# Split loads, separate statistics steps and fewer causal scores in a fused attention and windowed MLP kernel on eight cores

### Which function is being tuned?

```python
def reference(x, Wqkv, Wout, head_scales, head_dirs, ffn...):      # x: (4, 512, 128)
    xn = layernorm(x)
    return x + attn(xn) + ffn(xn)

def attn(x):                                # 8 heads of 16, causal over 512 tokens
    q, k, v = heads(x @ Wqkv)
    s = q @ k.T / sqrt(16) + head_scales * (q[:3] . dirs)(k[:3] . dirs)
    return softmax(where(causal, s, -inf)) @ v @ Wout

def ffn(x):                                 # two layers
    for l in range(2):
        h = shift_token(x)                  # the upper 64 features come from the token before
        q, k, v = split(h @ wqkv[l])        # 8 heads of 64
        q, k = rotary_xpos(l2norm(q) * q_scale[l], l2norm(k) * k_scale[l])
        x = x + local_attention(q, k, v) @ wo[l]     # windows of 64 tokens, and the window before
        h = layernorm(shift_token(x)) * ln_g[l] + ln_b[l]
        a, g = split(h @ w1[l] + b1[l])
        x = x + (a * gelu(g)) @ w2[l] + b2[l]
    return x
```

### What does the change do?

It does five things. (1) The first load holds only the first tile of x and the identity matrix (128 KB); the other three tiles follow after the q and k weights, which come in one transfer. The rotary factors come in two loads, those of the first tile and the rest, and so do the steps that build the tables from them. The other constants are loaded later. (2) The statistics of x are steps of ORDER (stat 0, stat 1) of their own. (3) In the causal branch the queries of tile 1 meet only keys 128 to 255 in mmax (one unit of four heads by 128 in place of two of two heads by 256), and the keys of tile 0 meet only queries from 320 on (two units of two heads by 192 in place of four of one head by 320); a further row of the stacked operands puts -1e30 on the rest. The mpv sums take the keys in the order 1, 0, 2, 3. (4) The half-tile of layer 1 (packed) makes scores of 64 keys in place of 128, with its exponentials, weights and sums. (5) ORDER is another one: the fillers "warm 0 12" stand behind the first qkv, and most steps move. The filler operand is 128 wide and read with a broadcast.

```diff
-KMAX = KPAD + 1
+KMAX = KPAD + 2
...
 def max_units(g):
     h = GH * g
     return ([([h + i], 3) for i in range(4)] + [([h + i], 2) for i in range(4)]
-            + [([h, h + 1], 1), ([h + 2, h + 3], 1)])
+            + [([h, h + 1, h + 2, h + 3], 1)])
+
+
+def max_keys(I):
+
+    return slice(0 if I > TILE0 else P, P * (I + 1))
 
 
 def exp_units(g):
     h = GH * g
-    return ([([h + i], 0) for i in range(4)] + [([h + i], 1) for i in range(4)]
+    return ([([h + i], 1) for i in range(4)] + [([h, h + 1], 0), ([h + 2, h + 3], 0)]
             + [([h, h + 1], 2), ([h + 2, h + 3], 2), ([h, h + 1, h + 2, h + 3], 3)])
 
 
 def first_query(J):
 
-    return max(PAD, P * J)
-
-
-NMU, NEU = 10, 11
+
+    return OWN if J == 0 else max(PAD, P * J)
+
+
+NMU, NEU = 9, 9
 NPM = 8
-UNITS_OF_J = [range(0, 4), range(4, 8), range(8, 10), range(10, 11)]
+
+KEYS_IN_TURN = (1, 0, 2, 3)
+UNITS_OF_TURN = [range(0, 4), range(4, 6), range(6, 8), range(8, 9)]
 
 
 
 
 
 ORDER = """
-warm 0 12, put 0 0, xn 0, warm 1 4, xT 0, xn 1, xT 1, geo, qkv 0 0, xcopy 0, xcopy 1, sums 0, qkv 0 1, mqkv 0,
-clear, rot 0 0, put 1 0, log 0, qkv 0 2, put 0 1, put 0 2, tables 0, get 0 0, rot 0 1, mqkv 1, newton 0,
-add 0 0, get 1 0, qkv 1 0, qkv 1 1, put 1 1, norm 0 0, mqkv 2, warm 2 5, qkv 1 2, split 0, rot 1 0, norm 0 1,
-norm 1 0, qkv 2 0, add 0 1*, warm 3 4, log 1, rot 1 1, sums 1, v 0, put 1 2, norm 1 1, qkv 2 1, get 0 1,
...
+clear, put 0 0, stat 0, put 1 0, warm 1 4, xn 0, get 0 0, xT 0, qkv 0 0, warm 0 12, stat 1, xcopy 0,
+tables 0 0, geo, put 0 1, xn 1, rot 0 0, xcopy 1, xT 1, qkv 0 1, rot 0 1, add 0 0, warm 2 5, sums 0, log 0,
+get 1 0, add 0 1*, tables 0 1, newton 0, qkv 0 2, mqkv 0, put 0 2, qkv 1 0, norm 0 0, split 0, rot 1 0, mqkv 1,
+qkv 1 1, get 0 1, put 1 1, norm 0 1, warm 3 4, rot 1 1, v 0, add 1 0, norm 1 0, sums 1, ropeT 0 0, qkv 1 2,
+add 1 1*, ropeT 0 1, get 0 2, newton 1, add 2 0, log 1, rot 2 0, qkv 2 0, put 1 2, split 1, norm 1 1*, mqkv 2,
+qkv 2 1, rot 2 1, score 0 1, v 1, add 2 1, ropeT 1 0, get 1 1, ropeT 1 1, sums 2, exp 0 1, weights 0 1*,
+qkv 2 2, score 1 0, get 1 2, warm 4 2, newton 2, bias 0, score 1 1, wT 0 1*, v 2, log 2, exp 1 0, warm 5 5,
+weights 1 0, weights 1 1, exp 1 1, norm 2 0, norm 2 1, pv 0, ropeT 2 0, ropeT 2 1*, wT 1 0, wT 1 1, score 2 0,
...
+    stack_rows = np.ones((KM - KPAD + 1, MH, T), np.float32)
+    stack_rows[:2] = 0
+    stack_rows[1, :, :P] = NEG
+    stack_rows[-1, :, OWN:] = 0
...
+        def rope_tables(eng, l, which):
+
+
             for j, lo, hi, at in ((0, 0, FD, 0), (1, 0, 32, 32), (1, 32, FD, 0)):
-                eng.tensor_tensor(
-                    rt[:, l, :, i0:, :].rearrange("p (w j) t d -> p w j t d", j=2)[:, :, j, :, lo:hi],
-                    rp[:, :, i0:, :].rearrange("p (w j) t d -> p w j t d", j=2)[:, :, j, :, lo:hi],
-                    qs[:, l, :, at:at + hi - lo].rearrange("p w (a d) -> p w a d", a=1)
-                    .to_broadcast([P, 2, NTW - i0, hi - lo]), ALU.mult).then_inc(s_tab, 1)
-                if l:
-                    eng.wait_ge(s_packed, 16)
+                if l and not which:
                     eng.tensor_tensor(rt[:, l, j, 0, lo:hi], pk[:, j, lo:hi], pk[:, 2, at:at + hi - lo], ALU.mult)\
                         .then_inc(s_tab, 1)
+                    continue
+                ts = slice(1, NTW) if which else slice(0, 1)
+                eng.tensor_tensor(
+                    rt[:, l, :, ts, :].rearrange("p (w j) t d -> p w j t d", j=2)[:, :, j, :, lo:hi],
+                    rps[which].rearrange("p (w j) t d -> p w j t d", j=2)[:, :, j, :, lo:hi],
+                    qs[l][:, :, at:at + hi - lo].rearrange("p w (a d) -> p w a d", a=1)
+                    .to_broadcast([P, 2, ts.stop - ts.start, hi - lo]), ALU.mult).then_inc(s_tab, 1)
+
+        def keys_of(n):
+
+
+            return slice(WIN if packed(n) else 0, P)
+
+        def score_of(at):
+
+            wd = P - keys_of(at[0]).start
+            return bank(("score",) + tuple(at), 0)[:, 0:NP * wd].rearrange("p (c j) -> p c j", c=NP)
...
+            sp.dma_start(xid[:, :, :], x_first).then_inc(s_first, 16)
+            sp.dma_start(Wf[:, 0, 0:2 * INNER], wqkv[0, :, 0:2 * INNER]).then_inc(s_wf[0], 16)
             sp.dma_start(xtok[:, :, :], x).then_inc(s_x, 16)
-            sp.dma_start(cf[:, :, :], consts).then_inc(s_first, 16)
-            for w in range(2):
-                sp.dma_start(Wf[:, 0, INNER * w:INNER * (w + 1)], wqkv[0, :, INNER * w:INNER * (w + 1)])\
-                    .then_inc(s_wf[w], 16)
             sp.dma_start(sm[:, :], small).then_inc(s_small, 16)
+            sp.dma_start(rqa[:, :], rope_first).then_inc(s_rope, 16)
             sp.dma_start(Wm[:, :], Wqkv).then_inc(s_main, 16)
-            sp.dma_start(rq[:, :], rope).then_inc(s_rope, 16)
-            sp.dma_start(Wf[:, 0, 2 * INNER:3 * INNER], wqkv[0, :, 2 * INNER:3 * INNER]).then_inc(s_wf[2], 16)
+            sp.dma_start(Wf[:, 0, 2 * INNER:3 * INNER], wqkv[0, :, 2 * INNER:3 * INNER]).then_inc(s_wf[1], 16)
+            sp.dma_start(rqb[:, :], rope).then_inc(s_rope_rest, 16)
             sp.dma_start(cb[:, :, :].bitcast(U16), masks).then_inc(s_masks, 16)
-
-            sp.dma_start(stk[KPAD:KM, :, :].bitcast(U16), stack_rows).then_inc(s_rows_in, 16)
-            sp.dma_start(stq[KPAD:KMAX, :, :].bitcast(U16), stack_rows[1:2, :, C0:T]).then_inc(s_rows_in, 16)
+            sp.dma_start(cf[:, :, :], consts).then_inc(s_consts, 16)
+
+            sp.dma_start(stk[KPAD:KM, :, :].bitcast(U16), stack_rows[0:KM - KPAD]).then_inc(s_rows_in, 16)
+            sp.dma_start(stq[KPAD:KMAX, :, :].bitcast(U16), stack_rows[KM - KPAD - 1:, :, C0:T]).then_inc(s_rows_in, 16)
...
-            dve.wait_ge(s_x, 16)
-            for g in range(len(X_TILES)):
-                for t in X_TILES[g]:
-                    dve.bn_stats(bst[:, t, :], xtok[:, t, :]).then_inc(s_st, 1)
-                slots_before = x_slots(g).start
-                for k, t in enumerate(X_TILES[g]):
-                    dve.wait_ge(s_st, slots_before + len(X_TILES[g]))
-                    dve.bn_aggr(bag[:, slots_before + k, :], bst[:, t, :]).then_inc(s_ag, 1)
-                dve.wait_ge(s_ag, x_slots(g).stop)
-                dve.tensor_scalar(vpe[:, x_slots(g)], bag[:, x_slots(g), 1], EPS, None, ALU.add).then_inc(s_vpe, 1)
...
+                if kind == "stat":
+                    g = st[1]
+                    dve.wait_ge((s_first, s_x)[g], 16)
+                    for t in X_TILES[g]:
+                        dve.bn_stats(bst[:, t, :], x_tile(t)).then_inc(s_st, 1)
+                    slots_before = x_slots(g).start
+                    for k, t in enumerate(X_TILES[g]):
+                        dve.wait_ge(s_st, slots_before + len(X_TILES[g]))
+                        dve.bn_aggr(bag[:, slots_before + k, :], bst[:, t, :]).then_inc(s_ag, 1)
+                    dve.wait_ge(s_ag, x_slots(g).stop)
+                    dve.tensor_scalar(vpe[:, x_slots(g)], bag[:, x_slots(g), 1], EPS, None, ALU.add).then_inc(s_vpe, 1)
+                elif kind == "xn":
                     g = st[1]
                     dve.wait_ge(s_rsx, g + 1)
                     for k, t in zip(range(NT)[x_slots(g)], X_TILES[g]):
-                        dve.tensor_scalar(xn[:, t, :], xtok[:, t, :], bag[:, k, 0:1], rsx[:, k:k + 1],
+                        dve.tensor_scalar(xn[:, t, :], x_tile(t), bag[:, k, 0:1], rsx[:, k:k + 1],
                                           ALU.subtract, ALU.mult).then_inc(s_xn, 1)
...
-                        mm(acc[:, :], spin[:, 0:P], spin[:, :])
+                        mm(acc[:, :], spin[:, :], spin[:, 0:1].to_broadcast([P, 512]))
...
-                    mm(o, identb, cb[:, m:m + 1, :].to_broadcast([P, NP, P]), True, False)
+                    if packed(n):
+                        o = o[:, 0:NP * WIN]
+                        mm(o, identb, cb[:, WIN1:WIN1 + 1, WIN:P].to_broadcast([P, NP, WIN]), True, False)
+                    else:
+                        mm(o, identb, cb[:, m:m + 1, :].to_broadcast([P, NP, P]), True, False)
                     pe.wait_ge(s_bdq, 2 * n + 2)
                     pe.wait_ge(s_kT, n + 1)
                     other = NTW if w else NTW - 1
                     for c in range(NP):
+                        if packed(n):
+                            i = mm(o[:, WIN * c:WIN * c + WIN], bdq[:, n % 2, c, w, :, :].rearrange("p a i -> p (a i)"),
+                                   kT[:, c, NTW, :], False, c == NP - 1)
+                            continue
                         i = mm(o[:, P * c:P * c + P].rearrange("p (b j) -> p b j", b=2),
                                bdq[:, n % 2, c, w, :, :].rearrange("p a i -> p (a i)"),
...
-                    wd = P * (I + 1)
+                    ks = max_keys(I)
+                    wd = ks.stop - ks.start
+                    diag = min(P, wd)
                     wait_emptied(pe, st, 0)
                     o = bank(st, 0)
                     pe.wait_ge(s_stk, N_STACKS)
```

(99 more changed lines are left out.)

18 lines of the change are left out of this document (7 added, 11 removed).

### Where does the old version spend its time?

The page is one execution under the profiler, slowest core; times in us unless marked ns, Lnnn a source line. Parts: engine busy times, 40 slices in busy tenths (PEclk is TensorE's granted clock), DMA queues, the critical chain, the costliest instruction groups (busy, mean ns, idle before and its releaser), DMA issues.

```text
span 109.3 us, 2427 instructions; the slowest of 8 cores (106.4 to 109.3 us)
## 1 busy us (share of the span) xinstructions
PE 97.9 (90%) x775; PEld 69.9 (64%) x775; DVE 80.8 (74%) x204; ACT 67.6 (62%) x196; POOL 38.2 (35%) x48
## 2 busy tenths in 40 slices
PE   5969379999794999899996899999999999999991
PEld 2323225456593898677892749456798589978990
DVE  1547999999689727899988779989997853434531
ACT  3103254389867846632840999997999998148420
POOL 4292416629540000958202048050330610941200
PEclk9999999999999769999999999999999999999999
DMA  2999999449899400000000010400000020000002
GB/s 64 233 251 305 332 308 303 155 123 173 150 192 143 92 0 6 0 0 0 6 0 0 7 44 4 96 9 0 3 0 9 0 48 6 0 0 0 6 0 60
DMA packets 5343, 8.54 MB, mean 78 GB/s; under 512 B 871, under 2 KB 3695, under 8 KB 5231
## 3 DMA queue, kind: packets, MB, share of 16 engines
q1 hardware_dynamic: 5331, 8.39, 30.5%
HBM read 6.46 MB, written 0.85 MB: 67 GB/s over the span
## 4 chain that ended last, share of the span: by engine, by line
PE 61%; DVE 18%; ACT 11%; issue 7%; ACTq 0%; DVEq 0%
PE ps L1180 43%; PE acc L1180 10%; ACT pw L868 5%; PE ps L1282 5%; DVE ss L1015 2%; DVE rs L1050 2%; PE ps L1255 2%; DVE qk L1045 2%; ACT pm L905 2%; DVE wmx L1072 2%; PE ps L1332 1%; DVE wgd L986 1%; DVE gl L1116 1%; DVE xT L971 1%; ACT bdq L847 1%
## 5 line engine op out<-in xcount | busy, mean ns | idle before, releaser
L1180 PE MATMUL ps<-Wf,xs 128*128 128x512 f32 (+1 forms) x36 | 17.3, 605 | 1.4 <-DVE rs L1050 0.7
L868 ACT ACTIVATE pw<-ps,wmx 128x128 f32<-128x128 f32 x40 | 14.1, 370 | 3.9 <-DVE wmx L1072 3.9
L1180 PE MATMUL ps<-cb 128*128 128x128 bf16 (+2 forms) x58 | 12.8, 248 | 0.4 <-ACT va L776 0.4
L1135 DVE TENSOR_REDUCE mmx<-ps 128x1 f32<-128x512 f32 (+2 forms) x20 | 11.6, 629 | 0.2
L578 POOL TENSOR_TENSOR qk<-qk,rn 128x512 f32<-128x512 f32 x7 | 7.7, 1105 | 11.3 <-DVE rn L1032 11.3
L634 POOL TENSOR_TENSOR pw<-pw,wrec 128x512 f32<-128x512 f32 x5 | 5.2, 1040 | 18.0 <-DVE wrec L1081 17.9
L853 ACT ACTIVATE sq<-ps 128x512 f32<-128x512 f32 x11 | 6.6, 600 | 7.4 <-PE ps L1180 4.7
L1180 PEld LDWEIGHTS ps<-kT,bdq 128*128 128x128 f32 x80 | 10.5, 193 | 1.0 <-issue 0.5
L1180 PE MATMUL acc<-spin 128*128 128x512 bf16 x32 | 9.9, 467 | 1.2 <-DVE spin L922 1.2
L1180 PE MATMUL ps<-kT,bdq 128*128 128x128 f32 x80 | 10.6, 276 | 0.3 <-DVE kT L594 0.3
L566 POOL TENSOR_TENSOR qk<-qk,rs 128x512 f32<-128x512 f32 x5 | 6.3, 1269 | 10.4 <-DVE rs L1050 8.0
(11 more groups left out here) (126 smaller groups left out, 217.5 us busy)
## 6 DMA issues: line engine op xcount, KB each, us to landing
lay<-in_layers SPq DMA_DIRECT2D x2, 789.0 KB, 10.4
ve<-va SPq DMA_DIRECT2D x8, 128.0 KB, 2.8
Wf<-in_wqkv SPq DMA_DIRECT2D x3, 256.0 KB, 5.6
Wf<-in_wqkv SPq DMA_DIRECT2D x1, 768.0 KB, 10.1
stk<-spill SPq DMA_DIRECT2D x6, 128.0 KB, 4.5
stq<-spill SPq DMA_DIRECT2D x6, 96.0 KB, 3.8
rq<-in_rope SPq DMA_DIRECT2D x1, 512.0 KB, 6.5
spill<-part SPq DMA_DIRECT2D x3, 128.0 KB
```

The lines of the kernel that those rows point to most:

```text
L868: act.activation(pw[:, b, w, c, :], src[:, P * c:P * c + P], ACT.Exp, bias=wmx[:, b, k:k + 1], accum_out=wsum[:, b, k:k + 1])\
L1135: dve.tensor_reduce(mmx[:, hs[0]:hs[-1] + 1, I - TILE0], src, AX.X, ALU.max, negate=True)\
L1180: return pe.matmul(o, a, b, start=start, stop=stop)
```

### What were the times without the change?

| | |
|---|---|
| time, median of 2 runs | 110.61 us (110.27 to 110.94) |
| the profiled execution's own time | 111.14 us |
| its span on the slowest core (core 6) | 109.3 us, other cores 106.4 to 108.7 |
| TensorE matmul busy | 97.9 us (90%), 775 instructions |
| VectorE busy | 80.8 us (74%) |
| ScalarE busy | 67.6 us (62%) |
| GpSimd busy | 38.2 us (35%) |
| chain that ended last, by engine | PE 61%, DVE 18%, ACT 11%, issue 7% |
| of it: filler matmuls on zeros (PE acc L1180 is these and the causal branch's mpv) | 10% |

### What was predicted before the run?

It took different engines to bound the kernel in turn, TensorE busy 90% of the span, VectorE and ScalarE in stretches. Gains of 2.0 + 1.2 + 0.7 + 0.5, less 0.6 for waits, gave 3.8 us less: 106.8 us, range 104.7 to 109.1.

### Did it help?

The kernel now needs 4.5% less time.

The kernel after took 105.63 us (median of 11 runs, 104.75 to 107.03), the kernel before beside it 111.47 us (10 runs, 109.96 to 112.53). The ratio is 0.955, with a 95% interval of 0.950 to 0.960: 4.5% of the 111.47 us, about 5.0 us less, where 3.8 were predicted.

The account below looks back on a forecast made before the run.

Parts of the forecast that it names:

- The start: Kernel start: earlier statistics, fillers run in idle time, first rot 0 0 near 12.7 us instead of 14.68; 2.0 us gained.
- The narrower scores: Causal branch and layer 1: fewer exponentials 1.2 us, fewer maximum reductions 0.7, narrower matmuls and half-width scores 0.5 of path.
- The other order: Whole kernel: waits that the changed order brings, 0.6 us taken off the gain.
- The way to the other side: Start: xn 1, causal operands and remaining qkv late, 12 fillers in the path; ends at 112.9 us; chance of slower 0.04.

### Why was the prediction right in time and wrong in its steps?

The time came out at 105.6 us in a range of 104.7 to 109.1, and the gain at 5.0 us instead of 3.8. The main cause: the new order, together with the loads and scores it was made for, keeps TensorE fed. Two parts add up. In front of layer 1 the kernel gains 2.6 us (the first matmul of layer 1, qkv 3 0, starts at 54.5 instead of 57.1 us, medians over the cores, which chance alone moves by up to 1 us); most of it is idle time of TensorE, 5.6 us up to there instead of 7.9. With the new order up to there and the old one behind it, the kernel took 108.14 us, a ratio of 0.983. Behind that step it gains 2.3 us more (46.0 us instead of 48.3 to the last rows, the same within 0.1 us on all cores), and there the new order and the narrower scores are needed together: narrow scores in the old order take 48.2 us, wide scores in the new order 48.7. There TensorE's matmul busy time fell from 47.3 to 45.7 us and its idle time from 1.0 to 0.3. The stretch of 46.0 us came out the same with the old order in the first half, though that kernel took 112.42 us in all, as the new loads in the old order put layer 1 back by 3.3 us.

- **The start was to bring 2.0 us, by releasing the first tile early and running the fillers in idle time.** The figure is near the 2.3 us lead of the first score and the 2.6 us of layer 1, but the step fails as a mechanism, and that the sum came near is partly luck. New loads and new start alone, with the old order from there, made the kernel slower: 113.59 us, a ratio of 1.033, although the first rot started 3.3 us earlier. (About 2.3 us of that is the order; the rest goes with falls of the granted clock.) The smaller load brought 0.13 us instead of the 0.4 counted, the weights released the first qkv at 7.42 us and not at 6.6, and the first rot came at 11.74 and not at 12.7. The twelve fillers ran in idle time only at first: they held TensorE from 9.28 to about 13.8 us, while the tiles that it had to transpose next were ready at 11.82. In the whole new kernel the lead falls from 2.8 us at the first rot to 0.9 at the third score, and comes back behind it.
- **Where it comes back** can be read in windows. Core 6 of the old kernel, then of the new one:

```profile
25.00:30.00 5.00, 4.42 (x30) 3.00 (x28) 3.98 (x8) 4.65 (x12) 3.85 (x4) 1.00 0.92 161
30.00:35.00 5.00, 3.98 (x33) 3.58 (x33) 4.34 (x14) 3.43 (x20) 1.26 (x1) 1.00 0.96 171
35.00:40.00 5.00, 4.43 (x33) 3.94 (x34) 3.22 (x7) 3.39 (x10) 0.00 (x0) 0.66 0.32 65
```

```profile
25.00:30.00 5.00, 4.69 (x27) 2.97 (x26) 4.93 (x12) 4.83 (x13) 3.99 (x4) 1.00 0.88 157
30.00:35.00 5.00, 5.00 (x43) 3.92 (x43) 4.30 (x15) 4.01 (x22) 4.06 (x4) 1.00 0.64 158
35.00:40.00 5.00, 5.00 (x76) 4.41 (x75) 2.78 (x5) 3.71 (x12) 0.00 (x0) 1.00 0.72 118
```

  The first figure behind the length is TensorE's busy time: it was idle for 2.2 us of these 15 and is idle for 0.3, and GpSimd takes 8.1 us of work instead of 5.1 in the same time. This is the term that the sum lacked. The last row of the old kernel has a stretch at half clock in it, but the idle time is there without one too: four cores whose clock did not fall there were idle for 1.5 us each from 30 to 40 us.
- **The narrower scores were to bring 2.4 us of path, by ScalarE and VectorE.** The sizes of the instructions were right: 502 ns for an exponential of 384 where 500 was estimated, and 686 for the reduction of four heads. Their worth was not a sum of sizes. Without the narrowing the new kernel took 108.92 us, 3.3 us more than with it; in the old order it brought nothing (48.2 us from qkv 3 0 to the last rows instead of 48.3), although ScalarE had 1.0 us less to do in the stretch from the first mpv to wo 1 0. There TensorE fell idle for 1.2 us instead. The prediction took ScalarE as the pace because it was 94% busy beside a full TensorE. In the end TensorE's own sum set the time: it is busy with matmuls for 45.7 of the 46.0 us.
- **The other order was to cost 0.6 us in new waits, and no gain was put down to it.** This is the step that failed. For loads and order together the sum was near: 2.0 less 0.6 is 1.4 us, and with wide scores they brought about 1.6 us. But the order is what earns it. Behind nearly the same new start the first score stands at 29.5 us in the old order and at 24.8 in the new one. In layer 1 the order did cost 0.4 us with wide scores (48.7 us instead of 48.3), as forecast in kind, but with narrow scores it took 2.2 us off (46.0 instead of 48.2): it is what lets the narrowing count.
- **The way to the other side** (fillers in the path behind the first qkv, late causal operands) is real: the fillers hold the second transpose, and with the old order behind that start the result is 3% slower. The new order repays it. The causal operands are late too, by less: in six of the eight cores of the new kernel the first causal maximum starts 0.09 to 0.10 us after the last transfer of its key operand has landed, with TensorE idle for 0.2 to 1.2 us before it (core 4: issued at 34.74, landed at 39.08, matmul at 39.17, idle 1.19). With the new order up to layer 1 and the old one behind it, all eight cores start it so. The row of core 4:

```profile
39.17 0.38 PE L1222 MATMUL ps<-stk,stq 98*128 98x512 bf16 x1 [1.19 <-issue]
```

A smaller part is the clock. In the executions compared, 27 of 120 core spans of the kernel before had a mean granted clock of 0.992 or less, with a median of 108.6 us, and the rest had 107.1; after the change it was 2 of 88. As the slowest of 8 cores counts, one fall in an execution is enough. Four executions of the kernel before without any fall took 109.9 us in the median, the eleven with one 110.5, so this explains about half a microsecond of the gain. Moving five fillers of the kernel before into TensorE's gap did not cure it (ratio 1.001). The kernel with only the first half of the new order had one such core span in 32. But the new order with wide scores had 11 in 24, in its profiled execution four cores at 0.81 for 4.7 to 4.9 us near 20 us and one at 0.50 for 3.4 us. What makes the falls rarer was not isolated.

What stays open: which steps of the new order do it was not taken apart further than by halves, and what an earlier issue of the last transfer ahead of the first causal maximum would bring at the end was not tried.

### What carries over to other kernels?

- Work taken off an engine can be worth nothing until the order lets the next one use the time (here 0.1 us in the old order, about 3 in the new one): try a removal in the old and in a new order before its value is judged, and judge it by the idle time of the engine that ends up full.
- An early first result is not a lead. Follow the medians of a few steps over all cores through the kernel; a start that moved rot 3 us forward and the sums behind it 4 us back was a loss.
- Split loads and the steps that read them go together: with the split loads but all statistics in front of the first use, the first normalized tile came 2.7 us later, and layer 1 began 3.3 us later.
